# A conv/attention network on one image per core: the first-layer products of each feed-forward chunk in three adjacent PSUM banks, read by one ScalarE instruction

### What is the reference?

```python
q_mul = lambda x: _float_quantize(x, 5, 2)     # fp8 with 5 exponent bits
q_acc = lambda x: _float_quantize(x, 5, 10)    # fp16
def _qlinear(x, W, b):
    y = q_acc(jnp.einsum('bsk,nk->bsn', q_mul(x), q_mul(W)))
    return q_acc(y + q_mul(b))
h = jax.nn.relu(_qlinear(x, W1, b1))
y = _qlinear(h, W2, b2)
...
t = t + _L2_ffn_ref(_ln_t(t), ...)
t = t + _L3_ffn_ref(_ln_t(t), ...)
```

### What does the change do?

The three products of a chunk go to three adjacent banks at fixed places (0 to 2 for even chunks, 3 to 5 for odd ones) and count as one item: one wait before the three matmuls, one signal after the last, one ScalarE instruction of 128 x 1344 elements that reads the three banks. VectorE waits once for that instruction, then does its three bias steps as before. `ff2` is in bank 6 in layer 2, in banks 6 and 7 by turns in layer 3. The norm's products of layer 2 go round banks 0 to 5 (before: round seven), with `gram` alone in bank 7.

```diff
+class Placed(Banks):
+    def __init__(self, pairs):
+        used = [0] * BANKS
+        self.at = {}
+        for key, bank in pairs:
+            self.at[key] = (bank, used[bank])
+            used[bank] += 1
 def ffn_products(norm_follows):
-    keys = [("ff1", c, i) for c in range(2) for i in range(NFT)]
+    def first(c):
+        return [(("ff1", c), NFT * (c % 2))]
+    pairs = first(0) + first(1)
     for c in range(NCH):
         if c + 2 < NCH:
-            keys += [("ff1", c + 2, i) for i in range(NFT)]
-        keys += [("ff2", c)]
+            pairs += first(c + 2)
+        pairs += [(("ff2", c), 2 * NFT if norm_follows else 2 * NFT + c % 2)]
     if norm_follows:
-        keys += [key for stage, c in NORM_AFTER if stage != "last" for key in norm_keys(stage, c)]
-    return keys
+        keys = [key for stage, c in NORM_AFTER if stage != "last" for key in norm_keys(stage, c)]
+        pairs += [(key, i % (2 * NFT)) for i, key in enumerate(keys)] + [("gram", 2 * NFT + 1)]
+    return pairs
...
+        def wide(c):
+            first = banks[("ff1", c)][0]
+            return s.psum[:, first:first + NFT, 0:CH]
...
                 def ff1(c):
+                    take(pe, ("ff1", c))
                     for i in range(NFT):
-                        take(pe, ("ff1", c, i))
-                        nc.tensor.matmul(ps(("ff1", c, i))[:, 0:CH], w1[:, 128 * i:128 * (i + 1)],
-                                         xq[:, c * CH:(c + 1) * CH], start=True, stop=True).then_inc(
-                                             filled(("ff1", c, i)), 1)
+                        last = nc.tensor.matmul(wide(c)[:, i, :], w1[:, 128 * i:128 * (i + 1)],
+                                                xq[:, c * CH:(c + 1) * CH], start=True, stop=True)
+                    last.then_inc(filled(("ff1", c)), 1)
...
                 def round1(c):
-                    for i in range(NFT):
-                        full(act, ("ff1", c, i))
-                        if c >= 2:
-                            act.wait_ge(act1_ready, NFT * (c - 2) + i + 1)
-                        nc.scalar.activation(sum1[c % 2][:, i, :], ps(("ff1", c, i))[:, 0:CH],
-                                             ACT.Copy).then_inc(emptied(("ff1", c, i)), 1)
+                    full(act, ("ff1", c))
+                    if c >= 2:
+                        act.wait_ge(act1_ready, NFT * (c - 1))
+                    nc.scalar.activation(sum1[c % 2][:, :, :], wide(c), ACT.Copy).then_inc(emptied(("ff1", c)), 1)
...
                 def bias1(c):
+                    moved(dve, ("ff1", c))
                     for i in range(NFT):
-                        moved(dve, ("ff1", c, i))
```

More of the change, by code:

```diff
@@ L103, in __getitem__ @@
         return self.at[key]
+class Placed(Banks):
[5 more added lines that the diff above has]
+            used[bank] += 1
+        assert len(self.at) == len(pairs)
 class Shared:
@@ L1697, in ffn @@
     x = s.x_cols if norm_follows else s.x
-    banks = Banks(ffn_products(norm_follows), alone=("gram",) if norm_follows else ())
+    banks = Placed(ffn_products(norm_follows))
     take, full, moved, ps, filled, emptied = make_waits(s, banks)
```

### What does the profiler show before the change?

One profiled execution on the slowest core, in us unless ns is written; L12 is line 12 of the kernel. 1 busy time (PEld: TensorE's weight loads), 2 busy tenths in 40 slices (PEclk: granted clock), 3 DMA queues, 4 the chain that ended last, 5 costly groups with the idle time before them and its releaser, 6 DMA issues. The chain is left out here.

```text
span 584.2 us, 7567 instructions; the slowest of 8 cores (573.9 to 584.2 us)
## 1 busy us (share of the span) xinstructions
PE 493.9 (85%) x2737; PEld 365.7 (63%) x2737; DVE 303.6 (52%) x802; ACT 191.0 (33%) x417; POOL 52.6 (9%) x43
## 2 busy tenths in 40 slices
PE   3999989999999775989994869988998995677964
PEld 1697877687986341487972457758997763264521
DVE  3798799646734525323140844403410454873756
ACT  4313002212021112441130643312240137872685
POOL 6202140000000000630000030000000000200011
PEclk9999989999999886966698859999997996866566
DMA  8600004330734421599107002467956720000002
GB/s 250 220 1 1 0 1 116 99 104 4 210 106 130 136 53 47 151 297 337 49 7 159 2 0 108 163 185 169 261 203 141 137 55 1 1 2 0 2 0 83
DMA packets 36168, 58.31 MB, mean 100 GB/s; under 512 B 2196, under 2 KB 31044, under 8 KB 35204
## 3 DMA queue, kind: packets, MB, share of 16 engines
q1 hardware_dynamic: 28196, 47.51, 28.4%
q10 hardware_dynamic: 7936, 10.32, 6.8%
HBM read 35.57 MB, written 22.25 MB: 99 GB/s over the span
## 5 line engine op out<-in xcount | busy, mean ns | idle before, releaser
L497 PE MATMUL psum<-stream_high,wconv_high 128*98 128x392 f32 (+1 forms) x248 | 81.2, 327 | 0.0
L497 PE MATMUL psum<-stream_low,wconv_high 128*98 128x392 f32 (+1 forms) x248 | 80.1, 323 | 0.0
L497 PE MATMUL psum<-stream_high,wconv_low 128*98 128x392 f32 (+1 forms) x248 | 80.0, 323 | 0.0
L145 PE MATMUL psum<-small_consts 128*128 128x320 f32 x122 | 40.3, 484 | 10.0 <-DMA small_consts<-small_in 10.0
L1344 ACT ACTIVATE xt<-psum,shift,rstd 112x96 f32<-112x96 f32 x112 | 39.2, 435 | 21.1 <-DVE shift L1371 21.0
L538 PE MATMUL psum<-band,vt 112*32 112x336 f32 (+6 forms) x312 | 40.5, 647 | 6.5 <-DMA band<-image 6.5
L497 PEld LDWEIGHTS psum<-stream_high,wconv_high 128*98 128x98 f32 x248 | 41.6, 168 | 5.8 <-issue 2.1
L497 PEld LDWEIGHTS psum<-stream_high,wconv_low 128*98 128x98 f32 x248 | 41.5, 167 | 4.0
L497 PEld LDWEIGHTS psum<-stream_low,wconv_high 128*98 128x98 f32 x248 | 41.7, 168 | 3.8
L145 PEld LDWEIGHTS psum<-small_consts 128*128 128x128 f32 x122 | 25.0, 212 | 21.3 <-DMA small_consts<-small_in 10.0
L538 PEld LDWEIGHTS psum<-band,vt 112*32 112x32 f32 x312 | 21.9, 132 | 24.6 <-issue 21.1
(11 more groups left out here) (254 smaller groups left out, 885.5 us busy)
## 6 DMA issues: line engine op xcount, KB each, us to landing
band<-image SPq DMA_DIRECT2D x30, 224.0 KB, 3.8
image<-prob SPq DMA_DIRECT2D x12, 392.0 KB, 4.3
turn<-rowf SPq DMA_DIRECT2D x6, 768.0 KB, 3.4
turn<-rowf ACTq DMA_DIRECT2D x6, 768.0 KB, 6.5
colin<-turn SPq DMA_DIRECT2D x12, 336.0 KB
colin<-turn ACTq DMA_DIRECT2D x12, 336.0 KB
m<-m_in SPq DMA_DIRECT2D x1, 3584.0 KB, 17.9
ma<-ma_in SPq DMA_DIRECT2D x1, 3584.0 KB, 27.5
```

Of the source, the lines that this page charges most:

```text
L145: nc.tensor.matmul(out[:, 0:WARM_COLS], s.k["ident"][:, :], s.small_consts[:, 0:WARM_COLS], start=True, stop=True)
L497: last = nc.tensor.matmul(ps(key)[0:2 * TAPS, 0:2 * pairs * QV], wconv[w][:, first:first + 2 * TAPS], rows if pairs == QC else rows[:, :, ...
```

### How long did it take before?

| | |
|---|---|
| time, median of 3 | 586.88 us |
| profiled execution: time, span of its slowest core | 585.96 us, 584.2 us |
| TensorE busy | 493.9 us, 85% |
| VectorE busy | 303.6 us, 52% |
| ScalarE busy | 191.0 us, 33% |
| first feed-forward part, first product to last residual addition | 491.86 to 511.91 us |
| second feed-forward part, the same | 561.06 to 581.03 us |

### What happened to the run time?

Change in run time: +0.78%.

The changed kernel takes 590.33 us (median of 17 runs), the kernel before 586.87 us in the same sessions (17 runs). The ratio is 1.0078, with a 95% interval of 1.0054 to 1.0102: 0.8% slower, about 4.6 us (3.2 to 6.0 by the interval; the two medians lie 3.5 us apart). One die or the other was disturbed in some executions of both kernels; the ratio leaves these out.

The account below looks back on a forecast made before the run. The prediction took VectorE to bound each feed-forward part at 2.23 us a chunk, and a 2.45 us loop after the change. Loops (1.15) and opening (1.5) add 2.65 us a part, 5.3 for two: 592.1 us, range 589.8 to 594.6.

Parts of the forecast that it names:

- VectorE paces each part before, ScalarE's saved instructions are worth nothing: Feed-forward parts before: VectorE's work is back to back at 2.23 us a chunk; fewer ScalarE instructions do not set the pace.
- The wide eviction takes about 1.30 us: ScalarE's 1344-column instruction: about 1.30 us, estimated from a slope of 0.84 ns a column; a third took some 0.55 us.
- A loop of bias, cast, wide eviction, bias takes 2.45 us, more than VectorE's 2.23: Each chunk after: links 0.64, 0.46, 1.30 and 0.05 make 2.45 us; six loops take 14.7 us, 1.15 more than 13.55.
- The opening costs 1.5 us: Start of each part: ScalarE waits for two more products at 0.39 us, and the eviction is 0.75 longer: 1.5 us.
- The tail is unchanged and bank reuse stays hidden: Behind each part's last bias nothing changes; bank reuse stays hidden because products are two chunks ahead.
- Sum 2.65 us a part: Each feed-forward part gets 2.65 us longer, 5.3 us for two.
- The way to the other side: Feed-forward parts: ScalarE paces, loop slack, two overheads of some 0.1 us saved in 14 chunks, 2.8 us: 584.1 us; faster 0.03.

### Why was the prediction right?

The main cause of the outcome is latency, not work. One ScalarE instruction of 1344 columns hands nothing on until it is done, and it stands in a loop of ScalarE and VectorE. With the wide eviction moved ahead of ScalarE's cast and nothing else changed, which opens that loop, the part went from 22.41 us to 20.23 and the kernel from 1.0078 to 0.9987 (0.9960 to 1.0015) of the time before. With the new banks kept but three evictions as before, the part took 20.05 us and the kernel 1.0005 (0.9978 to 1.0031) of that time. The forecast was 592.1 us, 5.3 above the kernel before; measured were 590.33 us and about 4.6 above. Every number below is for one feed-forward part, of which there are two.

- *VectorE paces each part before, ScalarE's saved instructions are worth nothing.* Held for the steps with additions. The step from one chunk's first bias to the next chunk's took 2.23 to 2.25 us in the last three steps of the kernel before, and with the loop opened, wide eviction and all, again 2.24 to 2.25. In its first two steps, 2.16 and 2.17 us, VectorE already waited 0.4 us each for ScalarE; the forecast took these steps into its 13.55 us without telling them apart. The saving exists, as the ScalarE rows before and after show:

```profile
570.31 1.43 ACT L1780 ACTIVATE sum_f<-psum 128x448 f16<-128x448 f32 x3
...
571.58 0.59 ACT L1797 ACTIVATE sum_f<-psum 96x448 f16<-96x448 f32 x1
```

```profile
577.26 1.27 ACT L1800 ACTIVATE sum_f<-psum 128x1344 f16<-128x1344 f32 x1
...
578.43 0.53 ACT L1816 ACTIVATE sum_f<-psum 96x448 f16<-96x448 f32 x1
```

The wide eviction to the next ScalarE instruction is 1.17 us, three evictions were 1.27. It is 0.10 us a chunk, on an engine that had to wait. The Trainium skill, page "Perfetto Trace Analysis", section "Optimizing Scalar/DVE Operations", gives about 51 ns of overhead for each ScalarE instruction on PSUM; by that page two instructions fewer save an estimated 0.10 us, and the trace agrees with its 0.10.
- *The wide eviction takes about 1.30 us.* The trace has 1.27 to 1.29. ScalarE's slope from 512 to 3136 columns carried over to an instruction that reads three banks.
- *A loop of bias, cast, wide eviction, bias takes 2.45 us, more than VectorE's 2.23.* Right in kind, slightly too long: the trace has 2.40. The change did not create this loop but lengthened it, from the 2.16 us of the first two steps before. Thus the six steps from the first to the seventh bias took 14.43 us where 14.7 were forecast, and before 13.55. The loop costs 0.88 us a part, forecast 1.15. This is the term that was mis-sized most. Of its parts the bias to cast was put at 0.64 and took 0.62, the cast to eviction at 0.46 and took 0.48, the eviction with its handing over at 1.35 and took 1.31. That 0.64 came so close is partly luck: in the rows it was read from, ScalarE went straight from an eviction to the cast (573.74 to 574.17) and was not waiting for the bias, so they show no more than that the link is not longer. In the first two steps before, the same distance is 1.12 and 1.13 us.
- *The opening costs 1.5 us.* The trace has 2.64 - 1.15 = 1.49. It has two halves. With three evictions of which the first waits for all three products it was 0.75 us, so waiting for the last product is one half. The other 0.74 is the longer instruction: 1.29 us against 0.54 for a third, from the rows.
- *The tail is unchanged and bank reuse stays hidden.* Nearly. From the seventh bias to the end the second part took 5.27 us before and 5.34 after. The fixed banks alone gave a ratio of 1.0005 (0.9978 to 1.0031). They do make the last second product of layer 2 wait for its bank, which ends the part 0.5 us later on six cores of eight when the evictions are in thirds; in the changed kernel it is 0.15 us on one core of eight.
- *Sum 2.65 us a part.* The trace has 2.37 and 2.44. The loop's 0.88 us in place of 1.15 makes up most of the difference.

The way to the other side (ScalarE paces, the loop is slack, two instruction overheads of 0.1 us each are saved in every chunk) would have given 584.1 us. The forecast set VectorE's gapless rows against it, but ScalarE's rows before are as gapless, at 2.16 us a chunk (570.31 to 572.47), so these rows alone did not decide it. That way fell by the steps of 2.40 us after the change, with ScalarE waiting 0.65 us for the bias in the first two and 0.22 in the others. Its saving was also put too high: two instructions fewer gave 0.10 us a chunk, not 0.2.

The sentence of the Trainium skill, page "Perfetto Trace Analysis", section "Optimizing Scalar/DVE Operations", on engines that are not saturated fits what was seen: if they are "causing bubbles on other engines, breaking up instructions may allow work to be completed sooner". The three evictions of the kernel before are such a broken-up instruction, and joining them cost 4.8 us in the two parts.

### What carries over to other kernels?

Before joining small instructions into a large one, look whether the next engine starts on the first piece. Follow the dependence once round through both engines' program orders and add up the links with the large instruction in: 2.40 us here against 2.24 of the engine that paced. Take each link from rows where it waits for the link before it. If the loop becomes the longer one, change the order so that the large instruction does not stand behind a step that needs the other engine's newest result; here exchanging two steps gave back 2.2 us of the 2.4 lost in the second part. At the start of a stage there is no work to hide behind, and the full latency shows, 1.49 us here.

### What did the runs show of the hardware?

In the first feed-forward part all second products share one bank when the banks are fixed. In the kernel with fixed banks and three evictions a chunk, what each core's TensorE clock was at the end decided whether the last of these products waited for the bank. These are two cores of it, by stretches of the first part (length; busy us and instructions of TensorE, its weight loads, VectorE, ScalarE, GpSimd; granted clock, DMA share, GB/s), first core 1, then core 0:

```profile
495.00:499.00 4.00, 2.29 (x10) 0.87 (x8) 3.93 (x12) 4.00 (x11) 0.93 (x2) 0.92 0.01 2
499.00:504.20 5.20, 4.27 (x18) 2.91 (x18) 3.50 (x9) 1.60 (x4) 0.52 (x1) 0.50 0.00 0
```

```profile
501.00:505.00 4.00, 3.64 (x10) 1.47 (x9) 3.93 (x13) 4.00 (x10) 0.74 (x2) 0.51 0.01 2
505.00:509.30 4.30, 2.47 (x18) 1.67 (x18) 3.69 (x10) 1.80 (x4) 0.47 (x1) 1.00 0.00 0
```

Core 1 had been at 0.92, with TensorE busy 57% of that stretch, and ended the part at 0.50, the level of 1.2 GHz; core 0 had been at 0.51, busy 91%, and ended it at 1.00, the level of 2.4 GHz. The last two second products, again core 1 and then core 0:

```profile
499.21 1.32 PE L1779 MATMUL psum<-hq_f,w2q 128*96 128x448 fp8e5 x3 [1.45 <-ACT sum_f L1818]
...
501.25 1.32 PE L1779 MATMUL psum<-hq_f,w2q 128*96 128x448 fp8e5 x3 [0.72 <-ACT sum_f L1818]
```

```profile
505.40 0.74 PE L1779 MATMUL psum<-hq_f,w2q 128*96 128x448 fp8e5 x3 [0.76 <-ACT sum_f L1818]
...
506.90 0.74 PE L1779 MATMUL psum<-hq_f,w2q 128*96 128x448 fp8e5 x3 [0.76 <-DVE hq_f L1844]
```

The part took 20.58 us on core 1 and 19.46 on core 0, with the same program. Of the 1.12 us between them 0.58 is the length of the last product, and nearly all the rest is its later start: at the low level the product before it holds the bank 0.58 us longer, and the last one waits for the bank instead of the cast. On the six cores with that wait the product before took 1.30 to 1.33 us, on the two without it 0.74.

In the changed kernel the last product took 1.32 to 1.33 us on all eight cores, and the first part 22.41 to 22.57 us. The 22.57 is the one core on which the product before took 1.33 us and the last one waited for its bank; on the other seven that product took 0.74 to 0.88.
